# Two decoder layers in fp32: the engines' loops over batches and key heads written out, every wait on a constant

## The chip, the cores and the metric

One core of a Trainium2 chip runs the whole program. The metric is the time of one execution on the device in microseconds (us); lower is better. TensorE (PE) multiplies, VectorE (DVE), ScalarE (ACT) and GpSimd (POOL) work on elements, and SyncE (SP) issues all DMA transfers. PEld is TensorE's weight load. Each engine has a sequencer of its own that takes instructions in program order; register operations, branches and semaphore operations are done by the sequencer and count as no busy time.

## The reference

Four blocks, each added to the stream x (2 batches, 512 tokens, 1024 columns), each on a layer norm of x:

```python
x = x + _L0_xattn_ref(_layernorm(x), ctx, wq, wk, wv, wo, ln_w)   # 32 heads of 32, 8 key heads, 1024 context rows
x = x + _L0_ffn_ref(_layernorm(x), W_base, b_base, W_router, A, B) # dense + 8 low-rank experts, 2 chosen
x = x + _L1_xattn_ref(_layernorm(x), ctx, Wq, Wk, Wv, Wo)          # 32 heads of 128, 4 key heads, 1536 rows
x = x + _L1_ffn_ref(_layernorm(x), A_w, B_w, Wq_w, keys)           # 64 low-rank experts, 16 chosen
```

Both attentions are softmax(q k^T / sqrt(d)) v with an output projection.

## The kernel before

All is fp32 in effect: each operand is split into a high part (written by ACT, `hi`) and a low part (input minus high part, written by DVE or POOL, `lo`), and a product is three matmuls, the lines 672, 673 and 674 of `mm3`. The order of the work is written out by hand, one program for each engine, and engines meet at semaphores that only count up. An engine waits with `wait_ge(semaphore, count)`.

Each of the five programs has a loop over the two batches, `with ENGINE.Fori(0, B) as b` (SP line 411, PE 683, ACT 1076, POOL 1305, DVE 1433). In it, the second attention is a loop over its four key heads, `with ENGINE.Fori(0, KV1) as h` (PE 959, ACT 1233, POOL 1401, DVE 1655; SP's at line 653 makes three turns and the fourth is written out). These are loops of the machine: b and h live in registers, and the end of the body is a register operation and a compare-and-branch. A count that depends on b or h, as

```python
sc.wait_ge(t_ready, n + 1)                     # p_split, n = chunk1(b, h, j, c)
sc.wait_ge(p_used, n + (1 + NUSED - slots))
hi(o[:, slot, :], ps[:, bank, :]).then_inc(p_hi, 1)
```

is worked out by the sequencer in a register ahead of the instruction that uses it. Addresses in DRAM that depend on b or h (`ds(b, 1)`) are registers too. An instruction can carry one wait itself. A second one rides on a register operation or on a semaphore instruction ahead of it.

Steps that the text speaks of:

- The turn of b. SP's last work of a batch is four stores of x to `out`, one after each pair of x's last sums (line 663). Its first work of the next batch is to load a weight chunk `graw` (line 415) and a context chunk `craw` (line 435). ACT makes gh and ch of them, POOL gl and cl, and with these PE can start (line 672).
- The turn of h. PE ends a head with the output projection, a gemm of 192 matmuls, and starts the next with the query projection `q_project` (weights qwh, qwl).
- The first attention (`max_scores0`, `scores0`, `pv0`, eight key heads of 16 units). ACT takes exp of each unit twice (lines 1146, 1150) and copies low parts of an output (line 1160, `low_out0`), which DVE adds (line 1575) and SP stores in part (line 494).
- The second attention. PE transposes the probabilities (line 813), ACT splits them (`p_split`, line 1066 with ph), DVE makes pl, PE multiplies by v (line 672 with v1h). Between these splits ACT takes the exp of the next query head (`exp1`, line 1237), and PE's next scores (line 672 with k1h) wait for that through `e_done`.

Of the kernel before, what the change touches and what calls it, by code (L numbers as in the profile page):

```python
# [14 lines left out]
B, T, D = 2, 512, 1024  # L15
# [5 lines left out]
H1, KV1, HD1 = 32, 4, 128  # L21
# [66 lines left out]
def block_program(nc, x_in, ctxT, w_kv0, w_kv1, wq0, wo0, lnw, wbase, bbase, a0, b0, wr0,  # L88
                  wq1, wo1, aw, bw, wr1, keysT, out):
    ctx = ExitStack()  # L90
    with ctx:
# [305 lines left out]
        def _(sp):  # L397
# [10 lines left out]
            sp.sem_inc(out_stored, 16)  # L408
            for i in range(2):
                sp.sem_inc(sum0_stored[i], 16)  # L410
            with sp.Fori(0, B) as b:
                def load_g(w, src, cols=D, extra=0):

                    wait(g_lo, b * NG + extra + (w + 1))
                    sp.dma_start(graw[:, w % 2, 0:cols], src).then_inc(g_landed[w % 2], 16)
# [234 lines left out]
                            load_v1(h + 1, C0, C1)  # L650
                        load_g(G_WO1 + c, wo1[ds(h * (R1 * HD1) + c * P, P), :], extra=h * DC)

                with sp.Fori(0, KV1 - 1) as h:
                    head_weights(h, True)
                head_weights(KV1 - 1, False)
                for c in range(DC):
# [12 lines left out]
        def _(pe):  # L669
# [10 lines left out]

            pe.wait_ge(const_ready, 3)

            with pe.Fori(0, B) as b:
                def wait_acc(n):

                    pe.wait_ge(acc_evac, b * NACC + (n + 1))
# [269 lines left out]
                gemm(G_KV1, 0, A_KV1, [([], kv1_bank)] * DC, split_x(2))  # L956


                with pe.Fori(0, KV1) as h:
                    def scores1(j, t):  # L960
                        a = tile1(b, h, j, t)


                        pe.wait_ge(e_done, a + (2 if j > 0 else 1))
                        if t == 0:
                            pe.wait_ge(qt_lo, head1(b, h, j) + 2)
                        w = slice(t * P, (t + 1) * P)
                        for k in range(3):
                            m = slice(k * 512, (k + 1) * 512)
                            mm = mm3(ps[:, s_bank(j, t) + k, :], q1h[:, j % 2, w], q1l[:, j % 2, w], k1h[:, m], k1l[:, m], True, True)  # L970
                        mm.then_inc(s_ready, 1)
# [91 lines left out]
        def _(sc):  # L1063
# [9 lines left out]
            hi(wrh[:, :, RC0:RC0 + E0], wr0_raw[:, :, :]).then_inc(const_hi, 1)  # L1073
            hi(wrh[:, :, 0:RD1], wr1_raw[:, :, :]).then_inc(const_hi, 1)

            with sc.Fori(0, B) as b:
                def g_split(w, extra=0, slots=0):

                    sc.wait_ge(g_landed[w % 2], b * (NG * 8) + slots + (w // 2 + 1) * 16)
                    sc.wait_ge(g_used, G(b, w - 2) + extra)  # L1080
                    n = cols_of(w)
                    hi(gh[:, w % 2, 0:n], graw[:, w % 2, 0:n]).then_inc(g_hi, 1)
# [147 lines left out]
                    wait_slot(sc, b, ST_KV1 + k)  # L1230
                    evac(k, stage(ST_KV1 + k)[0], F_KV1, G_KV1 + 7)

                with sc.Fori(0, KV1) as h:
                    def exp1(j, t):
                        sc.wait_ge(mx_done, tile1(b, h, j, t) + 1)
                        k = s_bank(j, t)
                        sc.activation(e1[:, (j % 2) * TT + t, :], ps[:, k:k + 3, :].rearrange("p a n -> p (a n)"),  # L1237
                                      ACT.Exp, bias=nmax[:, j % 2, t:t + 1], accum_out=rs[:, j % 2, t, 0:1]).then_inc(e_done, 1)
# [56 lines left out]
        def _(po):  # L1295
# [6 lines left out]
            po.affine_select(out=ident[:, :], in_=ident[:, :], compare_op=ALU.not_equal, fill=1.0, base=0,  # L1302
                             pattern=[[-1, P]], channel_multiplier=1).then_inc(const_ready, 1)

            with po.Fori(0, B) as b:
                def lo(o, i, h):

                    return po.tensor_tensor(o, i, h.bitcast(F32), ALU.subtract)  # L1308
# [11 lines left out]
                def inv_root(i):  # L1320
                    po.wait_ge(ln_dve, b * NLN + (i + 1))
                    po.tensor_tensor(rstd[:, :], ve[:, :], neghalf[:, :], ALU.pow).then_inc(ln_pool, 1)  # L1322
# [74 lines left out]
                for w in range(G_A0, G_KV1 + 8):  # L1397
                    g_split(w)
                    if w == G_V1 + 3:
                        inv_root(3)  # L1400
                with po.Fori(0, KV1) as h:
                    for j in range(R1):
                        q_split(head1(b, h, j))
                    for c in range(R1):
                        g_split(G_WO1 + c, h * DC)
# [8 lines left out]
        def _(v):  # L1414
# [15 lines left out]
            v.tensor_tensor(wrl[:, :, w0], wr0_raw[:, :, :], wrh[:, :, w0].bitcast(F32), ALU.subtract).then_inc(const_ready, 1)  # L1430
            v.tensor_tensor(wrl[:, :, w1], wr1_raw[:, :, :], wrh[:, :, w1].bitcast(F32), ALU.subtract).then_inc(const_ready, 1)

            with v.Fori(0, B) as b:
                links = [0]

                def link(ins):
# [215 lines left out]
                    evac(k, V_KV1 + k, *reversed(stage(ST_KV1 + k)))  # L1652


                with v.Fori(0, KV1) as h:
                    def max1(j, t):
                        v.wait_ge(s_ready, tile1(b, h, j, t) + 1)
                        v.tensor_reduce(nmax[:, j % 2, t:t + 1], ps[:, s_bank(j, t):s_bank(j, t) + 3, :].rearrange("p a n -> p (a n)"), X, ALU.max,  # L1658
# [111 lines left out]
```

## Time and profile before

| | us |
|---|---|
| median of three runs | 3783.33 (3781.89 to 3786.07) |
| profiled execution, its own time | 3783.91 |
| span of its instructions | 3782.0 |
| PE busy | 3584.5 (95%) |
| DVE, ACT, POOL busy | 1948.3, 1767.7, 1179.2 |
| mean granted clock of TensorE | 0.986 of full |

The 1.9 us between the span and the profiled execution's time lie outside the instructions. PE's busy time is a union of modelled spans, so the pitch from one matmul's start to the next is the better measure: where nothing holds it up, a matmul of 512 columns starts 0.22 to 0.24 us after the one before.

### The profile page before, as it was taken

The page shows a single profiled execution, that of the slowest core. Times are in us where ns is not written, and L with a number is a line of the kernel's source. Part 1 is how long each engine was busy: PE and PEld are TensorE (multiplying, and loading weights), DVE is VectorE, ACT ScalarE, POOL GpSimd, SP SyncE. Part 2 cuts the span into 40 slices and gives each one's busy share as a digit, 9 for nine tenths or more (in the row PEclk, how much of TensorE's full clock was granted, in tenths as well). Part 3 has the DMA queues.
Part 4 walks back from the last instruction along what each step waited for, and adds up shares of the span by engine and source line. Part 5 has one row for each costly group of instructions (what it writes and reads, how often), then busy time and mean ns, then how long its engine had stood idle before and what let it go on. Part 6 is the DMA issues. An engine that isn't in the chain of part 4 may idle for free.

```text
span 3782.0 us, 50720 instructions
## 1 busy us (share of the span) xinstructions
PE 3584.5 (95%) x16896; PEld 2804.7 (74%) x16896; DVE 1948.3 (52%) x2504; ACT 1767.7 (47%) x2487; POOL 1179.2 (31%) x591
## 2 busy tenths in 40 slices
PE   8999999899999999999889999998999999999998
PEld 7666678787787787787676656786877877877876
DVE  5666212455455455455556663124554554554555
ACT  3678522454354454454236785224543544544542
POOL 5688743111111111111256887431111111111112
PEclk9999999999999999999999999999999999999999
DMA  5111334202002002000251113342021020021002
GB/s 176 42 43 29 101 115 137 78 29 68 29 29 67 29 29 67 29 29 28 74 176 44 41 29 101 115 137 78 29 68 29 29 67 29 29 67 29 29 28 73
DMA packets 187100, 231.86 MB, mean 61 GB/s; under 512 B 19728, under 2 KB 128272, under 8 KB 186832
## 3 DMA queue, kind: packets, MB, share of 16 engines
q1 hardware_dynamic: 186832, 228.36, 19.2%
q8 instruction: 160, 2.62, 0.3%
q14 instruction: 108, 0.88, 0.1%
HBM read 181.64 MB, written 33.82 MB: 57 GB/s over the span
## 4 chain that ended last, share of the span: by engine, by line
issue 71%; POOL 27%; PE 1%; POOLq 0%; DVE 0%; ACT 0%; DVEq 0%
POOL pl L1308 10%; POOL gl L1308 9%; POOL qwl L1308 4%; POOL cl L1308 2%; POOL act L1369 0%; PE ps L672 0%; PE ps L673 0%; PE ps L674 0%; POOL x L1395 0%; POOL rstd L1322 0%; POOL vw L1340 0%; POOL kp L1349 0%; POOLq L1311 0%; PE ps L738 0%; POOL vx L1341 0%
## 5 line engine op out<-in xcount | busy, mean ns | idle before, releaser
L1066 ACT ACTIVATE ph<-ps 128x512 fp32r<-128x512 f32 x768 | 457.1, 598 | 811.3 <-PE ps L813 811.3
L1308 POOL TENSOR_TENSOR gl<-graw,gh 128x1024 fp32r<-128x1024 f32 (+1 forms) x204 | 420.7, 2063 | 1177.5 <-ACT gh L1066 1177.5
L1444 DVE TENSOR_TENSOR pl<-ps,ph 128x512 fp32r<-128x512 f32 x768 | 520.9, 685 | 391.3 <-ACT ph L1066 391.3
L1658 DVE TENSOR_REDUCE nmax<-ps 128x1 f32<-128x1536 f32 x256 | 449.8, 1757 | 388.6 <-PE ps L674 388.6
L1308 POOL TENSOR_TENSOR qwl<-qraw,qwh 128x1024 fp32r<-128x1024 f32 x64 | 152.4, 2381 | 1271.6 <-ACT qwh L1066 1271.6
L1066 ACT ACTIVATE gh<-graw 128x1024 fp32r<-128x1024 f32 (+1 forms) x204 | 188.5, 924 | 674.3 <-PE ps L674 632.6
L1308 POOL TENSOR_TENSOR pl<-e,ph 128x1024 fp32r<-128x1024 f32 x192 | 454.2, 2382 | 94.2 <-ACT ph L1150 93.2
L813 PE MATMUL ps<-ident,e 128*128 128x128 f32 x3072 | 457.4, 272 | 5.9 <-ACT e L1237 5.7
L813 PEld LDWEIGHTS ps<-ident,e 128*128 128x128 f32 x3072 | 380.0, 141 | 107.5 <-ACT e L1237 11.2
L1237 ACT ACTIVATE e<-ps,nmax 128x1536 f32<-128x1536 f32 x256 | 394.2, 1540 | 89.6 <-DVE nmax L1658 89.6
L1519 DVE TENSOR_REDUCE half<-ps 128x1 f32<-128x512 f32 x512 | 344.7, 687 | 116.1 <-PE ps L761 113.5
L672 PE MATMUL ps<-ph,v1h 128*128 128x512 f32 x768 | 336.1, 438 | 34.2 <-DVE pl L1444 30.4
L1444 DVE TENSOR_TENSOR al<-act,ah 128x512 fp32r<-128x512 f32 x90 | 199.8, 2221 | 313.0 <-ACT ah L1066 312.7
L672 PE MATMUL ps<-k1h,q1h 128*128 128x512 f32 x768 | 319.1, 415 | 41.6 <-ACT e L1237 23.1
L674 PE MATMUL ps<-k1h,q1l 128*128 128x512 f32 x768 | 306.7, 399 | 0.0
L673 PE MATMUL ps<-k1l,q1h 128*128 128x512 f32 x768 | 305.4, 398 | 0.0
L674 PE MATMUL ps<-ph,v1l 128*128 128x512 f32 x768 | 303.0, 395 | 0.0
L673 PE MATMUL ps<-pl,v1h 128*128 128x512 f32 x768 | 300.2, 391 | 0.0
L672 PE MATMUL ps<-gh,ah 128*128 128x512 f32 x720 | 283.5, 394 | 10.4 <-POOL gl L1308 5.7
L673 PE MATMUL ps<-gl,ah 128*128 128x512 f32 x720 | 282.3, 392 | 0.0
L674 PE MATMUL ps<-gh,al 128*128 128x512 f32 x720 | 281.9, 392 | 0.0
L761 PE MATMUL ps<-kp,qp 96*128 96x512 f32 x512 | 233.9, 463 | 27.2 <-DVE al L1444 10.8
(179 smaller groups left out, 6477.0 us busy)
## 6 DMA issues: line engine op xcount, KB each, us to landing
graw<-in_wo_dram SPq DMA_DIRECT2D x80, 512.0 KB, 3.3
qraw<-in_wq_dram SPq DMA_DIRECT2D x64, 512.0 KB, 4.1
craw<-in_ctxT_dram SPq DMA_DIRECT2D x32, 512.0 KB, 3.7
graw<-in_w_kv_dram SPq DMA_DIRECT2D x48, 256.0 KB, 2.7
graw<-in_wq_dram SPq DMA_DIRECT2D x16, 512.0 KB, 4.5
qp<-qh SPq DMA_DIRECT2D x128, 64.0 KB, 2.0
graw<-in_wbase_dram SPq DMA_DIRECT2D x16, 512.0 KB, 3.4
graw<-in_w_kv_dram SPq DMA_DIRECT2D x16, 512.0 KB, 3.8
```

The source lines that it names most:

```text
L672: pe.matmul(o, wh, mh, start=start, stop=False, skip_group_check=not check)
L673: pe.matmul(o, wh, ml, start=False, stop=False, skip_group_check=not check)
L674: return pe.matmul(o, wl, mh, start=False, stop=stop, skip_group_check=not check)
L761: pe.matmul(ps[:, item_bank(g, k), :], qp[0:NK0, g % 2, j, t * P:(t + 1) * P], kp[0:NK0, g % 3, half * 512:(half + 1) * 512], start=True, ...
L813: tr = pe.transpose(ps[:, bank, t * P:(t + 1) * P], e[:, t, c * P:(c + 1) * P], ident[:, :])
L1066: return sc.activation(o, i, ACT.Copy, scale=scale)
L1237: sc.activation(e1[:, (j % 2) * TT + t, :], ps[:, k:k + 3, :].rearrange("p a n -> p (a n)"), ACT.Exp, bias=nmax[:, j % 2, t:t + 1], accum_ ...
L1308: return po.tensor_tensor(o, i, h.bitcast(F32), ALU.subtract)
L1444: return v.tensor_tensor(o, i, h.bitcast(F32), ALU.subtract)
L1519: v.tensor_reduce(half0[:, t, j, half:half + 1], ps[:, item_bank(g, k), :], X, ALU.max).then_inc(mx0_done, 1)
L1658: v.tensor_reduce(nmax[:, j % 2, t:t + 1], ps[:, s_bank(j, t):s_bank(j, t) + 3, :].rearrange("p a n -> p (a n)"), X, ALU.max, negate=True) ...
```

## The change

Every `with ENGINE.Fori(0, n) as i` becomes `for i in range(n)`, ten in all. The Python loop writes the body out n times, with b and h as numbers. Nothing else is edited.

```diff
@@ SP
-            with sp.Fori(0, B) as b:
+            for b in range(B):
...
-                with sp.Fori(0, KV1 - 1) as h:
+                for h in range(KV1 - 1):
                     head_weights(h, True)
@@ PE
-            with pe.Fori(0, B) as b:
+            for b in range(B):
...
-                with pe.Fori(0, KV1) as h:
+                for h in range(KV1):
@@ ACT
-            with sc.Fori(0, B) as b:
+            for b in range(B):
...
-                with sc.Fori(0, KV1) as h:
+                for h in range(KV1):
@@ POOL
-            with po.Fori(0, B) as b:
+            for b in range(B):
...
-                with po.Fori(0, KV1) as h:
+                for h in range(KV1):
@@ DVE
-            with v.Fori(0, B) as b:
+            for b in range(B):
...
-                with v.Fori(0, KV1) as h:
+                for h in range(KV1):
```

The arithmetic instructions and transfers of each engine stay the same and in the same order. What changes is what stands between them. The rows below are the built programs. "waits" names the semaphores that a row waits for; where a row names several, the last one is carried by the instruction itself and those ahead of it by semaphore instructions of their own, which are not shown.

ACT before, in the second attention: the splits of the transposed probabilities. REGISTER_ALU computes the count for the next wait, and carries the first wait itself; ISA is another register operation (a multiply and an add in one).

```order
L1066 ACTIVATE qwh<-qraw 128x1024 [waits qt_done,q_landed]
L1164 ISA
L1165 REGISTER_ALU [waits t_ready]
L1066 ACTIVATE ph<-ps 128x512 [waits p_used]
L1165 REGISTER_ALU [waits t_ready]
L1066 ACTIVATE ph<-ps 128x512 [waits p_used]
L1235 REGISTER_ALU
L1237 ACTIVATE e,rs<-ps,nmax 128x1536 [waits mx_done]
```

ACT after, the same place, with the exps between:

```order
L1066 ACTIVATE qwh<-qraw 128x1024 [waits qt_done,q_landed]
L1066 ACTIVATE ph<-ps 128x512 [waits p_used,t_ready] x2
L1237 ACTIVATE e,rs<-ps,nmax 128x1536 [waits mx_done]
L1066 ACTIVATE ph<-ps 128x512 [waits p_used,t_ready] x3
L1237 ACTIVATE e,rs<-ps,nmax 128x1536 [waits mx_done]
```

The register operation is gone, and the two waits have changed places: t_ready, the first in the source, is now carried by the ACTIVATE, and p_used by a semaphore instruction ahead of it. The same holds for st_ready and lo0_pool at line 1146, and for pv0_done and sum0_stored at half of line 1160's copies.

PE before, the first product with v of a query head:

```order
L1006 REGISTER_ALU
L813 MATMUL ps<-ident,e 128x128 [waits p_lo]
L813 MATMUL ps<-ident,e 128x128 x3
L976 REGISTER_ALU [waits act_done]
L672 MATMUL ps<-ph,v1h 128x512 [waits p_lo]
L673 MATMUL ps<-pl,v1h 128x512
L674 MATMUL ps<-ph,v1l 128x512
L964 REGISTER_ALU
L672 MATMUL ps<-k1h,q1h 128x512 [waits e_done]
```

PE after:

```order
L813 MATMUL ps<-ident,e 128x128 [waits p_lo]
L813 MATMUL ps<-ident,e 128x128 x3
L672 MATMUL ps<-ph,v1h 128x512 [waits p_lo,act_done]
L673 MATMUL ps<-pl,v1h 128x512
L674 MATMUL ps<-ph,v1l 128x512
L672 MATMUL ps<-k1h,q1h 128x512 [waits e_done]
```

Here p_lo moves from the matmul to a semaphore instruction, and act_done to the matmul. This is so at 64 matmuls, and at 56 of line 761 mx0_done makes room for q_packed.

SP before, the start of the loop's body and, below the dots, its end; the branch leads from there back to L411's ISA:

```order
L411 ISA
L415 DMA graw<-in_w_kv_dram 128x512 [waits g_lo]
L435 ISA
L435 DMA craw<-in_ctxT_dram 128x1024
L400 REGISTER_ALU
...
L400 REGISTER_ALU
L663 DMA out_dram<-x 128x1024 [waits acc_evac]
L411 REGISTER_ALU
L411 COMPARE_AND_BRANCH
```

SP after, at the same place:

```order
L663 DMA out_dram<-x 128x1024 [waits acc_evac] x4
L415 DMA graw<-in_w_kv_dram 128x512 [waits g_lo]
L435 DMA craw<-in_ctxT_dram 128x1024
L415 DMA graw<-in_w_kv_dram 128x512 [waits g_lo]
L435 DMA craw<-in_ctxT_dram 128x1024
L444 DMA x<-in_x_in_dram 128x4x1024 [waits out_stored]
```

Between the stores of one batch and the loads of the next nothing stands any more, and the register operations ahead of craw and x, which held their addresses, are gone.

## Rows read from the trace of the kernel before

**Rows 1.** the page, busy time and share of the span of each engine

```profile
PE 3584.5 (95%) x16896; PEld 2804.7 (74%) x16896; DVE 1948.3 (52%) x2504; ACT 1767.7 (47%) x2487; POOL 1179.2 (31%) x591
```

**Rows 2.** the waits: who <- what, us in total, times, longest

```profile
PEld ps L672 <- ACT e L1237: 60.1, 128, 0.9
...
PEld ps L672 <- DVE pl L1444: 43.7, 40, 2.3
...
PE ps L672 <- DVE pl L1444: 30.4, 16, 2.1
...
PE ps L672 <- ACT e L1237: 23.1, 64, 0.5
```

**Rows 3.** timeline at the turn of b: start us, us, engine line op, [idle before <-releaser]

```profile
1886.60 0.39 PE L674 MATMUL ps<-gh,al 128*128 128x512 f32 x1
1892.04 0.35 SPq L415 DMA_DIRECT2D graw<-in_w_kv_dram  x1
...
1897.27 1.06 ACT L1066 ACTIVATE ch<-craw 128x1024 fp32r<-128x1024 f32 x1 [1.82 <-DMA craw<-in_ctxT_dram]
...
1900.89 0.79 PE L672 MATMUL ps<-ch,gh 128*128 128x512 f32 x1 [13.89 <-POOL cl L1308]
```

**Rows 4.** sequencers' branches and register operations: ns min/median/max, first and last start

```profile
L411 SPq COMPARE_BRANCH  x2: 34/42/50, 1888.3 to 3779.4; - x2
...
L959 PEldq COMPARE_BRANCH  x8: 83/3431/3892, 960.4 to 3701.3; - x8
...
L1165 ACTq ALU_OP  x768: 35/35/42, 704.3 to 3659.4; - x192
...
L1145 ACTq ALU_OP  x188: 35/35/35, 129.1 to 2296.9; - x188
```

**Rows 5.** windows: length, busy of PE, PEld, DVE, ACT, POOL; PEclk, DMA share, GB/s

```profile
1887.00:1890.00 3.00, 0.00 (x0) 0.00 (x0) 0.72 (x2) 0.00 (x0) 0.00 (x0) 1.00 0.97 373
1890.00:1892.00 2.00, 0.00 (x0) 0.00 (x0) 0.00 (x0) 0.00 (x0) 0.00 (x0) 0.88 0.12 45
```

**Rows 6.** timeline of PE at a turn of h

```profile
3138.08 0.39 PE L673 MATMUL ps<-gl,ah 128*128 128x512 f32 x1
3138.30 0.39 PE L674 MATMUL ps<-gh,al 128*128 128x512 f32 x1
3138.88 0.50 PE L672 MATMUL ps<-xh,qwh 128*128 128x512 f32 x1 [0.19 <-DVE x L1496]
```

**Rows 7.** timeline, a piece of a head in the second attention

```profile
767.69 0.60 PE L813 MATMUL ps<-ident,e 128*128 128x128 f32 x4
...
768.40 0.60 ACT L1066 ACTIVATE ph<-ps 128x512 fp32r<-128x512 f32 x1 [1.23 <-PE ps L813]
...
768.89 1.54 ACT L1237 ACTIVATE e<-ps,nmax 128x1536 f32<-128x1536 f32 x1
...
770.57 0.19 PEld L672 LDWEIGHTS ps<-k1h,q1h 128*128 128x128 f32 x1 [0.19 <-ACT e L1237]
```

**Rows 8.** timeline, two of ACT's copies of L1160 and the matmuls before

```profile
244.74 0.59 PE L852 MATMUL ps<-ex,vx 128*97 128x512 f32 x1
...
245.36 0.58 ACT L1160 COPY qraw<-ps 33x512 f32<-33x512 f32 x1 [0.78 <-PE ps L852]
...
252.61 1.45 PE L852 MATMUL ps<-ex,vx 128*97 128x512 f32 x3
...
254.17 0.58 ACT L1160 COPY qraw<-ps 33x512 f32<-33x512 f32 x1 [0.72 <-PE ps L852]
```

**Rows 9.** timeline, DVE and SP woken by one semaphore

```profile
419.34 0.68 DVE L1575 TENSOR_TENSOR act<-ps,qraw 32x512 f32<-32x512 f32 x1 [2.44 <-ACT qraw L1160]
...
419.55 0.23 SPq L494 DMA_DIRECT2D sum0s<-qraw  x1
```

**Rows 10.** window after a stall of PE, columns as in rows 5

```profile
993.80:997.20 3.40, 3.36 (x9) 2.58 (x9) 0.69 (x1) 0.58 (x3) 0.00 (x0) 0.50 0.15 42
```

**Rows 11.** the page, PE's queue of instruction fetches: packets, MB, share

```profile
q8 instruction: 160, 2.62, 0.3%
```

## The prediction

> **What bounds the kernel now.** First the busy shares [rows 1]: PE is busy for 95% of the span, and no other engine for more than 52%. So a saving counts only where PE stands still. Second, the chain of waits [rows 2], to see for whom PE stands: for ACT's exp of the second attention 128 + 64 times (83.2 us), and for DVE's low part pl 40 + 16 times (74.1 us). Part of the waits of PEld is hidden, as weights are loaded ahead of the matmul. Third, the timelines at the places where the loops turn [rows 3, 6], with the sequencers' own records [rows 4], and fourth a piece of the second attention [rows 7] and of the first [rows 8], to see what a register operation ahead of an instruction costs when its engine is being waited for. Between these places PE runs at the pitch of its matmuls, and register operations of its sequencer are taken while the array works off what is queued.
>
> **The turn of b, −3.5 us.** PE starts the last matmul of batch 0 at 1886.60 and the next at 1900.89 [rows 3]: 14.3 us, the longest hole of the run. It is a chain: SP issues the first load at 1892.04, the context chunk lands and ACT starts ch at 1897.27, POOL makes the low part, PE starts. SP's compare-and-branch begins at 1888.3 and lasts 42 ns [rows 4], yet nothing is issued before 1892.04: 3.7 us. The loads that follow have no wait that is still open, and the DMA engines are at rest from 1890 on (share 0.12, after 0.97 before) [rows 5], so neither a semaphore nor a full queue explains it. On PE, where a compare-and-branch does stand in the record with the time until it is through, it takes 3431 ns in the median of 8 [rows 4]. Both say the same: after a jump back the sequencer waits about 3.4 us for its instructions. Without the jump SP issues the loads some 3.5 us sooner. The stores are not through by then: they fill the DMA engines until about 1890 [rows 5], so at the pessimistic end the loads begin to move only at 1890, 2.0 us ahead of before; the small load needs little bandwidth, and I take −3.5 (−2.0 to −4.2, the latter with the register operations of the first loads). The same jump on the four other engines is covered: each of them has nothing to do there until craw lands.
>
> Here the Trainium skill ("Advanced Engine Details and Errata", section Control Flow Timing) speaks against the gain: about 108 ns for a compare-and-branch; by that the turn of b is worth 0.1 to 0.2 us. Its page "Runtime: NRT & Kernel Launch" (section Instruction fetch mechanics) says that a taken branch whose target isn't in the window forces a fetch before execution goes on, and so sides with the 3.7 us between the branch and the load.
>
> **The turns of h, −0.5 us.** PE's branch of L959 takes 3.4 us [rows 4], but PE's sequencer runs ahead of its array, and the matmuls queued behind the branch are late by only 3138.88 − 3138.30 = 0.58 us against a pitch of 0.23 [rows 6]: 0.35 us. There are six such turns. The others I take to be narrower, as PE's lead over its array differs from head to head; together −0.5, 0.08 each in the mean (0 to −2.1, six times 0.35). On ACT, DVE, POOL and SP the jump lies under the gemm of 192 matmuls.
>
> **ACT's shorter wakes, −8 us.** Now an ACTIVATE whose wait stands last is preceded by a register operation that carries the first wait. In rows: ACT's copy of line 1160 starts at 245.36 when its matmul ends at 245.33 (244.74 + 0.59), 0.03 us later; where the wait rides on a register operation it starts at 254.17 after an end at 254.06, 0.11 us later [rows 8]. The split ph shows the same 0.11 us: 768.40 after 767.69 + 0.60 [rows 7]. So the form is worth 0.08 us each time ACT stands idle at it. After the change the orders above show t_ready on the ACTIVATE itself, at all 768 splits, and st_ready at 188 exps (the counts in [rows 4]); the wait ahead of it is for a buffer that has long been free, and its semaphore instruction is taken while ACT idles. Does it reach PE? In [rows 7] the chain is transposes → ph at 768.40 → exp at 768.89 → PE's weight load at 770.57: ACT is the last link, and a split 0.08 earlier makes the scores start 0.08 earlier. Such waits number 192 [rows 2]. All of them would give −15.4; where PEld alone waits, some of it is hidden. I count the 64 of PE in full and a quarter of the 128 (−7.7), and for the first attention a token, −0.3, since POOL's low parts follow the exps there. Bounds: −5.1 (the 64 alone) and −30 (192 and all 188).
>
> **Waits that get longer, +1.5 us.** The two waits change places on PE as well: at 64 products of line 672 p_lo now rides on a semaphore instruction and act_done on the matmul. No row shows such a matmul with p_lo open behind a semaphore instruction; the nearest is ACT's 0.08 for a wait that doesn't ride on the instruction [rows 8]. PE waits for pl in 56 cases [rows 2]; at most all are of this kind, +4.5, and if p_lo is there no later than act_done, 0. The stalls are few and long (up to 2.3 us), about one of three I take to be at such a matmul: +1.5. The 56 moved waits for q_packed are long met and cost nothing under the matmuls ahead. What queues behind such a matmul is PE's whole program, so the cost would be full.
>
> **SP's chains, −2.0 us.** SP loads or stores behind a semaphore and a register operation. DVE and SP are woken by the same semaphore; DVE starts at 419.34 and SP issues at 419.55 [rows 9], 0.21 later. Half of that, about 0.12, is the register operation and the move of the address. Four such loads in a row at the end of the first attention make −0.5 a batch, and the stores and loads ahead of the second attention about as much: −2.0 in all (0 to −3.0).
>
> **Start and changes of stage, −0.6 us.** A register operation takes 35 ns [rows 4]; at the start and where a stage begins with an idle PE some 16 of them stand in the chain. Elsewhere the 768 + 188 of ACT's, and PE's, lie under work (0 to −1.2).
>
> **The sum.** −3.5 − 0.5 − 8.0 + 1.5 − 2.0 − 0.6 = −13.1 us. The profiled execution took 3783.9 (3782.0 plus 1.9 outside the instructions), 0.6 above the median, which is within the three runs' spread; 3783.9 − 13.1 = 3770.8, −0.35%. A measurement of this kernel tells 0.2%, 7.6 us, from no change. The bounds of the terms, if all went one way, are −25.9, so 3758 (with ACT's at −15.4: −4.2 − 2.1 − 15.4 + 0 − 3.0 − 1.2), and −2.6, so 3781 (−2.0 − 0 − 5.1 + 4.5 − 0 − 0).
>
> **Rivals.** *ACT's wakes don't reach PE* (0.17). Another input of the same matmul, DVE's maximum or POOL's part, is as late as ACT's exp, and the term falls to −1. For it: DVE is 52% busy, as much as ACT's 47% [rows 1]. Against it: [rows 2] name ACT's exp as the last in 192 cases. Time 3777.8, within 0.2%.
>
> *The jump is cheap and SP's hole has another cause* (0.06), say the stores ahead of it: turn of b −0.3, turns of h 0. Then −9.4: 3774.5. Against it: the 3.7 us after a branch of 42 ns, with idle DMA engines [rows 4, 5]. The figure of 108 ns in the Trainium skill (page and section as above) would make this case the true one; this case's trace doesn't agree, with its median of 3431 ns.
>
> *The moved waits cost more* (0.07). All 56 waits for pl at +0.08, and PEld's with them, while ACT gives −5.1: −3.5 − 0.5 − 5.1 + 4.5 − 2.0 − 0.6 = −7.2, 3776.7, within 0.2%.
>
> *The clock is not lowered any more* (0.07). After the longest stall of a head, up to 2.3 us [rows 2], PE runs at a granted clock of 0.50 (1.2 of 2.4 GHz) for 3.4 us [rows 10], so that about 1.7 us are lost. With one in each of eight heads, and none of them left after the change, −13.6 more: 3757. Against it: the stall is only shortened by the 0.08 or so of a wake.
>
> *Slower: the instruction stream* (0.05). Written out, ACT, DVE, POOL and SP each execute a program that is new throughout, and PE's is as long as what it executes. PE fetches 160 packets, 2.62 MB [rows 11], 16 KB each. If each block of 16 KB came late by more than (13.1 + 7.6)/160 = 0.13 us, the kernel would be slower by over 0.2%; at 0.25 us a block +40, less 13.1: 3811. Against it: the 160 packets are fetched already now, since a pass of the loop is far longer than a few blocks, and PE shows no holes in straight code.
>
> **How the numbers follow.** The forecast has 0.58. Faster by over 0.2%: 0.58 + 0.06 + 0.07, and 0.01 of the first rival, 0.72; within 0.2%: 0.16 + 0.07, 0.23; slower 0.05. The range runs from the clock's 3757 to 3779, a little above the first rival, and leaves out the slow case and the ends of the bounds. The forecast's own range is 3765 to 3776.
>
> **What would show it.** At the turn of b SP's loads begin less than 0.3 us after its stores and PE's hole is 10.5 to 11 us. PE's hole at a turn of h is one pitch. A split ph starts 0.03 after its transposes where it waited for them. PE's waits for ACT's exp (83.2 us) shrink by 8 to 15 us, those for pl by nothing. The half-clock stretches remain. It is wrong if the exps start earlier and PE's next stall grows by as much, or if a hole appears in straight code every 16 KB.

## The result and the profile after

The changed kernel takes 3753.97 us (median of four runs, 3753.67 to 3754.61), beside 3782.61 of the kernel before (3777.41 to 3786.07): a ratio of 0.9926, 95% interval [0.9908, 0.9943]. That is 28.6 us less. Forecast were 13.1 us less, 3770.8, in a range of 3757 to 3779. The direction was right, the size was not, and the time lies 3 us below the range.

The page of the changed kernel, busy time by engine and PE's queue of instruction fetches:

```profile
PE 3570.7 (95%) x16896; PEld 2800.0 (75%) x16896; DVE 1949.0 (52%) x2504; ACT 1770.1 (47%) x2487; POOL 1181.8 (31%) x591
...
q8 instruction: 134, 2.20, 0.2%
```

Against [rows 1] every engine has the same instructions, but PE is busy for 13.8 us less. Part of that is the clock: 6.8 us by the table below. The rest isn't taken apart here; busy time is a union of modelled spans, and a wait shorter than the modelled end of the matmul ahead of it counts as busy. Against [rows 11] PE fetches 134 packets where it fetched 160: the straight program is not dearer to bring in, it is cheaper.

The turn of b in the changed kernel, the timeline:

```profile
1874.21 0.39 PE L674 MATMUL ps<-gh,al 128*128 128x512 f32 x1
1875.85 0.39 SPq L415 DMA_DIRECT2D graw<-in_w_kv_dram  x1
1876.29 0.77 SPq L435 DMA_DIRECT2D craw<-in_ctxT_dram  x1
...
1880.97 1.06 ACT L1066 ACTIVATE ch<-craw 128x1024 fp32r<-128x1024 f32 x1 [0.65 <-DMA craw<-in_ctxT_dram]
...
1884.56 0.76 PE L672 MATMUL ps<-ch,gh 128*128 128x512 f32 x1 [9.96 <-POOL cl L1308]
```

From the last matmul to the first of the next batch it is 10.35 us (1874.21 to 1884.56), where [rows 3] had 14.29: 3.9 less. SP's load comes 1.64 us after that matmul, where it came 5.44 after it.

The waits of the changed kernel that answer to [rows 2] (who waits <- for what: us in total, times, longest):

```profile
PEld ps L672 <- ACT e L1237: 46.4, 86, 0.8
PE ps L672 <- DVE pl L1444: 31.1, 16, 2.2
...
PE ps L672 <- ACT e L1237: 18.5, 64, 0.4
PEld ps L672 <- DVE pl L1444: 17.5, 16, 2.0
```

PE and PEld wait 18.3 us less for ACT's exp (64.9 for 83.2). For pl, PE waits 0.7 us more. PEld's waits put down to pl fell from 43.7 us in 40 times to 17.5 in 16; with ACT's loops alone written out they are 43.1 in 40, so this comes with the other engines' programs, and it didn't shorten the stalls of the array for pl. Near the start of each of the eight heads the pitch between the last transpose and the first product with v, which this text calls the stall at the head of each head, has grown from 2.35 to 2.44 us. It is the moved wait: the stall is 2.44 us wherever PE's loop over h is written out, and 2.35 in the experiments that keep it.

And ACT's split where it waits for its transposes, the changed kernel's timeline:

```profile
760.21 0.60 PE L813 MATMUL ps<-ident,e 128*128 128x128 f32 x4
760.84 0.60 ACT L1066 ACTIVATE ph<-ps 128x512 fp32r<-128x512 f32 x1 [1.91 <-PE ps L813]
```

It starts 0.03 us after they end (760.81), against 0.11 in [rows 7].

**The clock.** Windows of the changed kernel that begin about 3.3 us after the last transpose ahead of that stall, as in [rows 10] (length; busy of PE, PEld, DVE, ACT, POOL; PEclk, DMA share, GB/s):

```profile
705.10:708.50 3.40, 3.40 (x9) 2.67 (x9) 0.69 (x1) 0.49 (x2) 0.00 (x0) 0.50 0.05 14
987.40:990.80 3.40, 3.40 (x17) 2.75 (x17) 1.63 (x2) 1.03 (x3) 0.00 (x0) 1.00 0.03 9
1268.30:1271.70 3.40, 3.40 (x8) 2.72 (x9) 0.69 (x1) 0.36 (x1) 0.00 (x0) 0.50 0.01 4
1550.50:1553.90 3.40, 3.40 (x18) 2.78 (x18) 1.67 (x2) 1.03 (x3) 0.00 (x0) 1.00 0.02 7
2579.10:2582.50 3.40, 3.40 (x9) 2.68 (x9) 0.69 (x1) 0.48 (x1) 0.00 (x0) 0.51 0.03 8
2861.40:2864.80 3.40, 3.40 (x18) 2.82 (x18) 1.70 (x2) 1.03 (x2) 0.00 (x0) 1.00 0.04 12
3142.20:3145.60 3.40, 3.40 (x8) 2.72 (x9) 0.69 (x1) 0.38 (x1) 0.00 (x0) 0.50 0.02 5
3424.40:3427.80 3.40, 3.40 (x18) 2.79 (x18) 1.67 (x2) 1.03 (x2) 0.00 (x0) 1.00 0.03 8
```

Every second head runs on at full clock (17 or 18 matmuls in the 3.4 us), every other at half (8 or 9). In the first profile of before all eight were at half clock. The stall ahead of it is 2.44 us in all eight heads of the changed kernel.

**Where the 29.5 us of the two profiled executions lie.** By the start of its last matmul the changed kernel is 29.5 us ahead in these two executions (the medians differ by 28.6). Both kernels have the same 16896 matmuls in the same order, so the time from one matmul's start to another's can be compared stretch by stretch. Where the granted clock was at half I took off what each pitch of 0.38 to 0.48 us is above 0.222; that is the clock's part, in a column of its own. Change against the first profile of before, in us (stretches by the times of before; the stall from 2317.0 to 2320.7 is counted in the stretch from 2317 on):

```
                      0-429  429-700  700-1815  1815-1900  1900-2317  2317-2593  2593-3706  end | sum   | clock
                                      heads     turn of b                        heads
changed kernel         -2.7   -3.1     -4.7      -3.8        0.0       -3.3       -5.1     -0.1 | -22.7 |  -6.8
SP only                -1.9   -1.5     -0.2      -3.6        0.7       -2.7       -0.3      0.0 |  -9.5 |  -6.2
ACT only               -1.9   -2.0     -3.6      -1.0        0.4       -1.0       -4.8      0.3 | -13.7 |  -4.5
all but SP             -0.5   -1.2     -5.1      -1.1        1.5       -2.4       -5.5      0.2 | -14.1 | -16.0
splits' waits swapped  -1.7   -3.3     -0.8      -4.6       -0.5       -3.6       -1.7      0.6 | -15.6 |  -1.7
b only                 -2.6   -2.8      2.1      -4.5       -0.4       -3.8        1.6     -0.4 | -10.7 |  -4.6
```

The columns of the other kernels belong to the experiments below. A second profile of the kernel before itself differs from the first by up to 1.5 us in a stretch without the clock and by 2.0 us in the clock's column, so differences below that size say nothing.

**Two things scatter from execution to execution, and both bear on every sum here.** The first is the half-clock stretches. Of the 6.8 us of the clock, 4.9 lie in the heads (10.2 us in eight stretches before, 5.3 in four after, 1.2 to 1.4 each) and 1.9 elsewhere, for instance at 687 and 2322 us. The second is the turns of h. PE's branches of line 959 in the second profile of before, to be held against [rows 4] (ns, min/median/max), and the timeline of one of its turns:

```profile
L959 PEldq COMPARE_BRANCH  x8: 83/3738/4844, 962.7 to 3700.5; - x8
```

```profile
1533.32 0.39 PE L674 MATMUL ps<-gh,al 128*128 128x512 f32 x1
1534.59 0.49 PE L672 MATMUL ps<-xh,qwh 128*128 128x512 f32 x1 [0.88 <-DVE x L1496]
```

The pitch at this turn is 1.27 us, where the first profile has 0.23 at the same place. Summed over the six turns, what exceeds one pitch is 0.5 us in the first profile of before, 3.1 in the second, 1.6 to 3.3 in three experiments below that leave PE's loops as they are (ACT only, SP only, and the filler in the kernel before), and 0 in the changed kernel. The packets of PE's instruction queue show what the jump is. Six of the profiled kernels keep PE's loop over h, with 36 jumps back of line 959, and in each of these one packet of 16 KB lies inside the branch: it starts 0.9 to 2.5 us after the branch's start, takes 0.9 to 2.1 us, and 1.1 to 1.6 us after its end the branch is through. The array's hole over one pitch is the branch's length less 3.5 to 3.6 us, and nothing where the branch is shorter.

### The profile page after: what moved, and what is told of

It reads as the page before. It is cut to its first block, busy times and chain, and to the rows that moved or that the text cites. A ratio compares the mean times of both kernels' runs of the same rounds, so it can differ in the third digit from the quotient of the medians.

```text
span 3752.4 us, 43314 instructions
## 1 busy us (share of the span) xinstructions
PE 3570.7 (95%) x16896; PEld 2800.0 (75%) x16896; DVE 1949.0 (52%) x2504; ACT 1770.1 (47%) x2487; POOL 1181.8 (31%) x591
## 4 chain that ended last, share of the span: by engine, by line
PE 79%; DVE 8%; ACT 5%; issue 4%; POOL 3%; DMA 1%; SPq 1%; ACTq 0%; DVEq 0%
PE ps L672 21%; PE ps L674 20%; PE ps L673 20%; PE ps L813 7%; PE ps L761 3%; PE ps L852 2%; PE ps L831 2%; ACT e L1237 2%; DVE half L1519 2%; POOL pl L1308 1%; PE ps L849 1%; PE ps L850 1%; DVE nmax L1658 1%; DVE act L1575 1%; DVE al L1444 1%
```

## The experiments

**SP's loops alone, and all but SP's.** Theory 1 keeps the terms of the prediction and adds the clock: SP's issue sequence makes the turn of b and the changes of stage, ACT's wakes make the gain inside the heads. The rival of the first run is that the other engines' jumps count as much, that of the second that the gain is PE's and ACT's alone.

```diff
-            with sp.Fori(0, B) as b:
+            for b in range(B):
-                with sp.Fori(0, KV1 - 1) as h:
+                for h in range(KV1 - 1):
```

> Only SP's loops over b and h are written out. Theory 1 (SP's issue sequence is behind the hole at the turn of b and behind the late loads at the changes of stage): PE's hole at the turn of b falls from 14.3 to about 10.4 us, the stalls at 429, 637, 683, 2317 and 2573 us lose about 5 us together, so 9 us less without the clock: 3773, with 1.7 us more or less for each half-clock stretch that goes or comes. Rival (the jumps of the other engines count as much): the hole stays above 13 us and the time within 3 us of before.

It took 3771.8 us (3768.1 to 3774.9) beside 3780.0 of before, ratio 0.9979 [0.9969, 0.9988]. PE's hole at the turn of b fell from 14.29 to 10.81 us, 3.5 less, and nothing to speak of came inside the heads. The changes of stage (429 to 700, 2317 to 2593) gave 4.1 us, where 5 were expected.

> All loops but SP's are written out. Theory 1: the hole at the turn of b stays 14 us and the stalls at the changes of stage stay; ACT's shorter wakes give 7 to 8 us and the start 1: 3774, with 1.7 us for each half-clock stretch that goes or comes. Rival (the gain is PE's and ACT's alone): 3760 or less.

It took 3759.5 us (3753.7 to 3760.9), ratio 0.9948 [0.9931, 0.9964]: much less than the 3774 of theory 1, and about the rival's 3760. By the table 14.1 us lie in the stretches, which with the 9.5 of SP's kernel make up the changed kernel's 22.7 well enough, and 16.0 are the clock. This execution is the fastest of the four (3753.7; the others took 3759.4 to 3760.9), so a typical one has less of the clock's part. Six of its eight heads went on at full clock, which is worth 7.3 of the 16.0; the other 8.7 lie outside the heads, most of them near 125, 2014 and 2320 us. SP's jump stayed as dear: its timeline has the three last stores issued by 1875.24 and the next load at 1879.08. So in the turn of b (−1.1 here, −3.6 with SP alone) and in the heads (−10.6 here) the split is theory 1's. In the changes of stage it isn't: they lost 3.6 us without SP's loops, where theory 1 had them stay.

What SP has to do with the changes of stage, in the timeline of before, where PE starts the scores of the first head:

```profile
680.54 0.41 SPq L606 DMA_DIRECT2D k1l<-k1s  x1
...
683.00 0.38 SPq L610 DMA_DIRECT2D v1h<-v1s  x1
683.27 0.40 PE L674 MATMUL ps<-xh,qwl 128*128 128x512 f32 x1
683.49 0.45 SPq L610 DMA_DIRECT2D v1l<-v1s  x1
...
687.14 0.76 PE L672 MATMUL ps<-k1h,q1h 128*128 128x512 f32 x1 [3.47 <-DMA v1l<-v1s]
```

and the same place in the changed kernel:

```profile
677.79 0.37 SPq L610 DMA_DIRECT2D v1h<-v1s  x1
678.22 0.49 SPq L610 DMA_DIRECT2D v1l<-v1s  x1
...
680.39 0.40 PE L674 MATMUL ps<-xh,qwl 128*128 128x512 f32 x1
...
682.29 0.47 PE L672 MATMUL ps<-k1h,q1h 128*128 128x512 f32 x1 [1.50 <-DVE q1l L1447]
```

Before, SP issued the load of v1l 0.22 us after PE's last matmul, and PE's next matmul started 3.87 us after that one. Now it is issued 2.17 us ahead of that matmul, and the pitch that is left, 1.90 us, is put down to the next in line: DVE's q1l. A gain of 2.4 us on SP is 2.0 on PE.

**ACT's loops alone.**

> Only ACT's loops are written out. Theory (ACT's wakes are the gain inside the second attention): 0.08 us for each of about 96 stalls of PE, 7 to 8 us: 3775, clock apart. Rival (another input of the same matmul is as late): within 2 us of before, clock apart.

It took 3765.5 us (3760.5 to 3766.5), ratio 0.9959 [0.9945, 0.9973]: 10 us less than the 3775 expected, of which 4.5 are the clock and the rest lies mostly at the start and the changes of stage. Inside the heads it has 8.4 of the changed kernel's 9.8 us, and if the turns of h, which PE still makes, are left out, 9.4 stand beside 9.2. Its waits for the exp, and those of the kernel with the b loops alone, in which the splits keep their register operations; ACT only:

```profile
PEld ps L672 <- ACT e L1237: 46.1, 86, 0.8
...
PE ps L672 <- ACT e L1237: 17.8, 64, 0.4
```

b only:

```profile
PEld ps L672 <- ACT e L1237: 60.0, 125, 0.9
...
PE ps L672 <- ACT e L1237: 23.1, 64, 0.5
```

The waits shrink with ACT's loops over h: with the b loops alone they are as before (83.1 us for 83.2), with SP's loops alone 81.3. So the rival, that another input is as late as ACT's exp, is refuted.

**The splits' two waits exchanged.** All loops written out; only the order of two lines differs.

```diff
                 def p_split(n, bank, o, slot, slots):
-                    sc.wait_ge(t_ready, n + 1)
                     sc.wait_ge(p_used, n + (1 + NUSED - slots))
+                    sc.wait_ge(t_ready, n + 1)
```

> All loops written out, and in ACT's split of the probabilities the two waits change places, so that t_ready is carried by a semaphore instruction and p_used by the ACTIVATE. Theory (the form that carries the late wait counts): ACT starts the split 0.08 us after the transposes, not 0.02 us, PE's second attention gives back 0.06 us at about 96 stalls, 5 to 6 us: 3759 to 3760, clock apart. Rival (the register operations themselves were the cost): within 1 us of the changed kernel, 3754, clock apart.

It took 3762.5 us (3761.2 to 3766.4), ratio 0.9953 [0.9937, 0.997], 8.5 us more than the changed kernel by the medians, the clock included. A split in its timeline:

```profile
760.94 0.60 PE L813 MATMUL ps<-ident,e 128*128 128x128 f32 x4
761.63 0.60 ACT L1066 ACTIVATE ph<-ps 128x512 fp32r<-128x512 f32 x1 [1.96 <-PE ps L813]
```

It starts 0.09 us after the end at 761.54, not 0.03; the waits for the exp are back at 79.0 us (56.9 + 22.1). 7.3 of the 9.8 us inside the heads are given back (2.5 left). So the 768 register operations were not the main cost. What counts is on which instruction the late wait rides: without a register to work out, the compiler puts the first wait of the source on the ACTIVATE itself, and the first is the late one here.

**The loops over b alone.**

> Only the loops over b are written out, on all engines; the loops over h stay, and with them the register operations in the second attention. Theory by places: the turn of b -3.9, the start and stages up to the second attention -1.4 and -1.3, the changes of stage -3.1 and -3.3, and nothing inside the second attention: 13 us less than before without the clock, 3767, with 1.7 us for each half-clock stretch that goes or comes. Rival (the turns of h are worth as much as the waits inside): nothing inside the heads either way, but the whole of the 10 us of the second attention stands at its six turns, in the holes at 1810, 3134 and the like.

It took 3768.4 us (3767.9 to 3769.3), ratio 0.9969 [0.9957, 0.9981]. Outside the heads it has all that the changed kernel has. Inside them it is 3.7 us slower than the first profile of before, and 3.3 of that stand at the turns of h. PE's branches of line 959 in it, to be held against [rows 4] (ns, min/median/max):

```profile
L959 PEldq COMPARE_BRANCH  x8: 76/3885/5030, 955.1 to 3686.5; - x8
```

and its timeline at the first turn of h:

```profile
958.82 0.39 PE L674 MATMUL ps<-gh,al 128*128 128x512 f32 x1
960.08 0.49 PE L672 MATMUL ps<-xh,qwh 128*128 128x512 f32 x1 [0.88 <-DVE x L1496]
```

At this turn the pitch is 1.26 us, where the first profile of before has 0.23. A jump of 3.4 us is hidden by PE's lead over its array, one of 5.0 isn't. The profile puts the hole down to DVE, but the branch was through only at 959.72. It would be wrong to read this as a cost of writing out the b loops: over one pitch the six turns hold 3.8 us here, and 3.1 in the second profile of the kernel before. It is the scatter of the jumps, and the first profile of before happened to have short ones. Theory and rival both took the turns as fixed.

**Is it the clock?** PE fills the stall with eight matmuls that have no use. They write the bank of the first product with v, which starts anew behind them, so the outputs stay the same.

```diff
                         if c == 0:
                             pe.wait_ge(act_done, unit1(b, h, j) + 1)
+                            if j == 0:
+                                for _ in range(8):
+                                    pe.matmul(ps[:, PVB, :], k1h[:, 0:P], q1h[:, 0, :], start=True, stop=True)
```

> All loops written out, and eight matmuls of 512 columns more in each head (into the bank of the first product with v, which starts anew behind them), at the place where PE stands still for 2.44 us before that product. Theory (the half-clock stretch behind this stall comes from PE's standing still): none of the eight heads shows a half-clock stretch there; the changed kernel had four of them, so 5 to 7 us less than it, 3747 to 3749, and less spread between runs. Rival (the clock falls at other causes, or the filler pushes the product back): half-clock stretches at the same four places or more, 3754 to 3770 (64 matmuls are 14 us if none is hidden).

It took 3745.75 us (3744.73 to 3748.75), ratio 0.9909 [0.9894, 0.9925]. The first head of it, and the window of 11 us from the stall on:

```profile
701.23 2.09 PE L978 MATMUL ps<-q1h,k1h 128*128 128x512 f32 x8
703.55 0.50 PE L672 MATMUL ps<-ph,v1h 128*128 128x512 f32 x1 [0.23 <-DVE pl L1447]
```

```profile
701.00:712.00 11.00, 10.73 (x55) 8.29 (x54) 6.76 (x8) 4.83 (x8) 0.27 (x1) 1.00 0.17 48
```

The product starts 2.35 us after the last transpose, no later than without the filler (2.44). Without the clock's part this execution is 22.4 us shorter than the first profile of before, the changed kernel's 22.7. So the useless work is hidden, and the clock stays at 1.00, in all eight heads. It is the fastest version of this study, 8.2 us below the changed kernel. Not all of this is the filler's work. The clock's part is 8.6 us smaller than in the changed kernel's profile: 5.3 of that is in the heads, where the filler stands, but 2.7 is near 125 us, where one stretch of 3.4 us at half clock takes the place of one of 10.2, and no filler runs before 700 us. By an estimate from these numbers the filler by itself is worth about 5 us.

**Half the filler, and the filler in the kernel before.**

> As the filler, with four matmuls of 512 columns in place of eight, so that some 1.5 us of the 2.44 us stall stay. Theory (the clock falls where PE stands long enough at an unfavourable place in time, and 1.5 us is too short for it, as the stalls of 1.90 and 1.98 us in each head have no half-clock stretch behind them): none of the heads dips, 3745 to 3747. Rival (any stall there will do): two to four heads dip, 3749 to 3754.

It took 3747.4 us (3746.6 to 3747.5), ratio 0.9912 [0.9897, 0.9928]: no head has a half-clock stretch behind this stall, as the theory had it.

> The kernel before, loops of the machine and all, with the same filler of eight matmuls per head. Theory (in the kernel before all eight heads have a half-clock stretch behind this stall and the changed kernel keeps four): 8 times 1.7 less 0 to 2 us of filler that isn't hidden, 12 to 13 us less than before: 3768. Rival (the loop's kernel loses the clock for another reason, its branches or register operations): within 3 us of before, 3778 to 3783.

It took 3773.1 us (3770.4 to 3777.7) beside 3780.9, ratio 0.998 [0.9971, 0.9989]. No head has one in its profile either, so the theory's mechanism holds in the loops' kernel too. But it gave 7.8 us, not 12 or 13. The two profiled executions, 3783.9 and 3776.5, show where the rest went. The eight stretches were worth 10.2 us, about 1.3 each by the pitch of their matmuls and not 1.7; half-clock stretches elsewhere, where no filler stands, cost 3.2 more (one at 433 us that the first profile doesn't have); the turns of h cost 2.8 more; and 3.3 less in all at other places makes the 7.5 between them.

**The same work, later.** SP counts a semaphore up 32 times before its loop.

```diff
             sp.sem_inc(out_stored, 16)
+            for _ in range(32):
+                sp.sem_inc(sp_steps, 1)
```

> All loops written out, and SP counts one semaphore up 32 times more ahead of its loop, so that everything starts about 1 to 2 us later and nothing else differs. Theory (whether a head's stall is followed by a half-clock stretch depends on where it lies in time, as the 2.44 us stall is the same in all eight heads and four of them are followed by one): the same delay on all work, but another set or number of heads with half-clock stretches, so that the time differs from 3754 plus the delay by a multiple of 1.7 us. Rival (it depends on what the head does): the same four heads, 3754 plus the delay.

It took 3754.4 us (3754.1 to 3754.7), ratio 0.9931 [0.9917, 0.9944]. PE's first matmul came 1.8 us later than in the changed kernel, and the end only 0.5 us later. In the first batch the half-clock stretches stood behind the first and second head, where the changed kernel had them behind the first and third; in the second batch they stood behind the same heads. The number in the heads didn't change. That the delay moved the set is not shown: the next run changes it without any edit.

**The kernel before, profiled again.**

> The kernel before, profiled a second time. Theory (the spread of its times, 3776 to 3786, is the number and place of half-clock stretches, which change from execution to execution): a time by some us under 3783.9 goes with fewer half-clock stretches or with others, and matmul for matmul the rest is the same within 1 us. Rival (the spread has another cause, a DMA for instance): the same stretches as in the first profile at another time.

It took 3781.3 us (3777.8 to 3784.1), ratio 1.0001 [0.9992, 1.0011]. Its windows behind the eight stalls:

```profile
712.90:716.30 3.40, 3.40 (x8) 2.72 (x9) 0.69 (x1) 0.43 (x1) 0.00 (x0) 0.50 0.08 23
996.20:999.60 3.40, 3.40 (x9) 2.36 (x8) 0.69 (x2) 0.89 (x3) 0.00 (x0) 0.50 0.23 67
1279.50:1282.90 3.40, 3.40 (x9) 2.40 (x8) 0.69 (x1) 0.86 (x3) 0.00 (x0) 0.50 0.22 67
1564.20:1567.60 3.40, 3.38 (x17) 2.81 (x18) 1.68 (x2) 0.94 (x2) 0.00 (x0) 1.00 0.05 14
2602.60:2606.00 3.40, 3.39 (x17) 2.83 (x18) 1.71 (x2) 0.94 (x2) 0.00 (x0) 1.00 0.09 24
2883.70:2887.10 3.40, 3.40 (x10) 2.44 (x9) 0.89 (x2) 1.09 (x3) 0.00 (x0) 0.50 0.30 89
3167.00:3170.40 3.40, 3.40 (x9) 2.58 (x10) 1.06 (x2) 1.26 (x3) 0.00 (x0) 0.51 0.36 109
3452.20:3455.60 3.40, 3.37 (x18) 2.76 (x18) 1.64 (x2) 0.94 (x3) 0.00 (x0) 1.00 0.07 20
```

Five at half clock, three at full, behind a stall of 2.35 us in all eight. The program is the same, the stall is the same, and the set of heads is another one. This agrees with a sentence of the Trainium skill ("TensorE: Matmul & The Clock Gate", Part 1: The HAM clock gate), by which what watches the engine's activity runs free and doesn't start anew with the kernel, so that one kernel comes out differently from run to run. But it doesn't explain the whole spread, as the theory had it. The heads have 3.6 us less of the clock's part than in the first profile, other places 1.6 more, and the six turns of h are 2.6 us longer, by longer branches of PE; 1.5 us more stand between 429 and 700. Together the execution is only 0.9 us shorter, 3783.0. Kernels whose PE has straight code have one pitch, 0.23 us, at every turn, so this part of the scatter is gone in the changed kernel.

**Waits put in a better order.** On PE and ACT the wait that came last in the changed kernel was put first in the source wherever a semaphore instruction carried it (p_lo, e_done, qt_lo, nm_found; g_used), and the waits for kv_landed and acc_evac moved in between them at the first scores of a head. For example:

```diff
-                        pe.wait_ge(e_done, a + (2 if j > 0 else 1))
                         if t == 0:
                             pe.wait_ge(qt_lo, head1(b, h, j) + 2)
...
+                        pe.wait_ge(e_done, a + (2 if j > 0 else 1))
```

> All loops written out, and waits change places where the later one is now carried by a semaphore instruction: p_lo, e_done, qt_lo and nm_found on PE, g_landed on ACT. Theory (a semaphore instruction costs PE 0.06 us where it is late, 104 ns against 42 from the update to the start, 56 such cases): 3 us less than the changed kernel, clock apart: 3751. Rival (the early wait now becomes the late one, or the 0.06 us is hidden by the weight load): within 1 us, 3754.

It took 3755.7 us (3755.0 to 3757.3), ratio 0.9935 [0.9921, 0.9948]: slower than the changed kernel's 3754.0, and the rival's case. By the trace qt_lo had been the late one 8 times; once it stood first, e_done was late behind it 48 times. The pitches of the 48 scores that follow a transpose of PE's `broadcast_rinv` (line 820) went from 22.0 to 26.3 us in all, 0.09 each.

> The kernel with the filler, and of the exchanged waits only those that the run before showed to be the late ones: e_done ahead of p_lo at the transposes, nm_found ahead of mx0_done, g_used ahead of g_landed; qt_lo and p_lo stay as in the changed kernel. Theory (a late wait carried by the instruction itself is worth 0.06 us): 16 + 16 cases on PE, 2 us less than the filler alone, 3743 to 3744. Rival (those waits don't end PE's stall, something else is as late): 3745.8, within 1 us of the filler alone.

Here only the exchanges that the trace had borne out stayed, with the filler: 3748.2 us (3745.5 to 3748.7), ratio 0.9912 [0.9897, 0.9927]. That is not below the filler alone. Without the clock's part it is 22.8 us shorter than before, the filler alone 22.4, so at most 0.4 us came of the 32 cases. The clock's part is 3.1 us larger, 2.3 of it near 125 us again, and the filler alone stays the fastest.

## Why the prediction was wrong, by its steps

- **The turn of b, −3.5.** Right: −3.9, with the mechanism as said. SP's load follows its last store within 0.11 us, where it came 3.7 us after the branch. The hole, 10.35 us, is a little under the 10.5 to 11 that were to show it. The figure of about 108 ns for a compare-and-branch (the Trainium skill, "Advanced Engine Details and Errata", section Control Flow Timing) is not what this chip showed at a jump back: 3.7 us on SP to the next issue, 3.4 to 5.0 on PE. The rule of the Trainium skill ("Runtime: NRT & Kernel Launch", section Instruction fetch mechanics), that a taken branch outside the window stalls for a fetch, agrees with the trace: one packet of 16 KB inside each of PE's jumps back.
- **The turns of h, −0.5.** Against the one profile that the prediction could see the size holds (0.5 in all, 0.35 of it at 3138), and it is luck. The second profile of the same kernel has 3.1 us there, more than the bound of 2.1. A jump of 3.4 us is near what PE's lead covers, and the jumps reach 4.8. In the five other profiles that keep this loop the turns hold 1.6 to 3.8 us, so the term is worth more than the prediction had, and 0.5 was the shortest case.
- **ACT's shorter wakes, −8, and the moved waits, +1.5.** Right in mechanism: 0.08 us per wake, through to PE. With the turns the heads were forecast at −7.0 and gave −9.8. The waits for the exp shrank by 18.3 us, more than the 15.4 that 192 waits at 0.08 would give, and the array gained about half of that. The pl waits cost 0.7, not 1.5. I had counted a quarter of the weight loads' waits as real; it should have been more.
- **SP's chains, −2.0.** Wrong, the first of the two steps that failed in the sum. The changes of stage gave 6.4 us, and SP alone brings 4.1 of them. I priced the register operations of four loads, 0.12 us each. But SP issues there 16 stores and 4 loads one after the other, each with its own register operations and moves; the load of v1l at the end of that row came 2.4 us earlier. ACT's kernel gives 3.0 there by itself and all but SP's 3.6, the same places differ by up to 1.5 us between two profiles of one kernel, and how the engines share the gain isn't settled.
- **The start and the first attention, −0.6 with −0.3 of ACT's.** −2.7 in the first batch, 0.0 in the second. The repeated profile of before is itself 1.0 less in the first, so the size of this term is open.
- **The clock, a rival with 0.07.** The second step that failed, and without it the time would lie inside the range. I took it as all or none, eight stretches or zero, put it at nothing in the sum ("the half-clock stretches remain"), and made its going depend on a shorter stall. Neither was so. The stall became longer (2.44 us) and half of the stretches went. Which heads are hit changes from one execution of the same program to the next, for 8 and 5 of 8 before; what decides it is not shown. That is an expectation of some us and a spread, and belongs in every branch of the forecast, not in a rival of its own. It gave −6.8, 4.9 of it in the heads. Each stretch was worth 1.2 to 1.4 us, not 1.7.
- **The slower rival, the stream of instructions.** Nothing of it: 134 packets for 160, and no hole in straight code.
- **The base.** The profiled execution of before, 3783.9, had eight half-clock stretches in its heads, and is near the upper end of what that kernel does (3775.6 to 3786.1 over all its runs, with medians of 3780.0 to 3782.6). A sum against it starts too high by 1 to 4 us. I called it within the runs' spread and made nothing of it.

Added up: −3.9 − 9.8 − 6.4 − 2.6 (the rest) = −22.7, and −6.8 of the clock, −29.5 between the two profiled executions. Of the 16.4 us by which the forecast's 13.1 fell short of this, the clock has 6.8, the changes of stage 4.4 and the heads 2.8.

## What to carry to other kernels

Where an engine has two waits ahead of an instruction, find in the trace which comes last at that place, and see that it rides on the instruction itself; with constants the source's order decides it, and the wrong order cost 7.3 us in the heads here (8.5 by the medians). A turn of a loop of the machine cost a jump of 3.4 to 5.0 us on PE and 3.7 on SP, which is free only where the engine runs further ahead than that or has nothing to do; SP's jump, on the path at the turn of b, was worth 3.5 us. Before a small gain is read off two executions, count the stretches at half clock and measure the jumps in both, and profile the kernel before twice. Where TensorE stands still for two microseconds at a fixed place, some matmuls without use there can be worth several us: about 5 here by the estimate above, at eight places.

## What the runs showed of the hardware

- The granted clock after a stall of PE of 2.35 to 2.44 us was at half for 3.4 us behind some heads and at full behind others, in one execution, with the same stall: 8 of 8 and 5 of 8 in two executions of the same kernel, 4 of 8 in the changed one. The stalls of 1.90 and of 1.98 to 2.02 us in each head had none behind them in these three profiles, but with the splits' waits exchanged three of the stalls of 2.04 to 2.06 us had. With 0.9 us of matmuls in the long stall no head had one there.
- From the end of the releasing work to an ACTIVATE's start: 0.03 us with the wait on the instruction, 0.09 on a semaphore instruction ahead of it, 0.11 on a register operation ahead of it.
- A compare-and-branch that jumps back takes PE 3.4 to 5.0 us, with one 16 KB packet of its instruction queue inside it each time. The length scatters with the program unchanged: 3.4 to 3.9 us in the first profile of before, 3.4 to 4.8 in the second. Where the loop is left, it takes 0.08 us.
- On PE 3.5 to 3.6 us of such a jump are hidden by what the array still has queued; the rest shows as a hole, up to 1.4 us. On SP the branch shows 42 ns, and the next DMA is issued 3.7 us after it.
